# One block end moved: three maximum units go from the first stage into attention, three score products the other way

### What does this kernel compute?

```python
xn = _layernorm(x)
q, k = _apply_rope(q, cos, sin), _apply_rope(k, cos, sin)
scores = jnp.einsum('bhqd,bhkd->bhqk', q, k)
scores = jnp.where(causal, -jnp.inf, scores)
attn = jax.nn.softmax(scores / sqrt(D), axis=-1)
out = jnp.einsum('bhqk,bhkd->bhqd', attn, v)
x = x + out @ wo.T + bo + binarized_ffn(xn)
# the second layer (a gated cumulative mean and an FFN with 4-bit weights) follows
```

### Which lines change?

The first stage and the blocks after it use one PSUM tensor instead of one each. The last three of item 1's eight units leave the first stage; they are put ahead of the units already placed behind the first three score blocks of attention, one in each. The first stage's last two units (numbers 11 and 12) use banks 2 and 0. Behind them TensorE now makes the first three score blocks of item 0, in banks 4, 5 and 7, and attention leaves these out. The turning of item 1's maxima waits for its units in attention.

```diff
+    return {"ps": ctx.enter_context(nc.psum_tensor("kept_ps", [P, 8, CW], F32)), "score_ready": sem("score_ready"),
...
         def max_bank(i):
 
+            if i >= AFTER_BLOCKS:
+                return 2 if i % 2 else 0
             return 6 if i < ALONE or i % 2 else 4
...
                 elif i == ALONE:
                     pe.wait_ge(stack_copied, stacks_copied(1, 2))
+                elif i < AFTER_BLOCKS:
+                    pe.wait_ge(max_done, i - 1)
+                elif i == AFTER_BLOCKS:
+                    pe.wait_ge(mt_done, 1)
+                elif i == AFTER_BLOCKS + 1:
+                    pe.wait_ge(bin_added, 4)
                 else:
                     pe.wait_ge(max_done, i - 1)
...
+            def first_scores():
+                pe.wait_ge(shift_in, 32)
+                pe.wait_ge(max_done, AFTER_BLOCKS)
+                for i in range(FIRST_SCORES):
+                    nc.tensor.matmul(ps[:, BANKS_S[i], :], ks[:, i % 2, 0, 0:P], qs[:, i // 2, 0:CW],
+                                     start=True, stop=True).then_inc(kept["score_ready"], 1)
...
             for i in range(11, len(EARLY_UNITS)):
                 max_unit(i)
+            first_scores()
...
-EARLY_UNITS = [(n, u) for n in range(2) for u in max_units(n)]
+ALL_EARLY = [(n, u) for n in range(2) for u in max_units(n)]
+AFTER_BLOCKS, LATE = 11, 3
+EARLY_UNITS = ALL_EARLY[:-LATE]
+for at, late in zip([(0, 0, 0), (0, 0, 1), (0, 0, 2)], ALL_EARLY[-LATE:]):
+    PLACED.setdefault(at, []).insert(0, late)
+BANKS_S, FIRST_SCORES = (4, 5, 7), 3
...
-                if n >= 2:
-                    pe.wait_ge(mm_done, n - 1)
+                pe.wait_ge(mm_done, n)
...
-                        nc.tensor.matmul(ps[:, score_bank(u), off:CW], ks[:, i % 2, g, kt * P:kt * P + P],
-                                         qs[:, 2 * g + i // 2, c * CW + off:c * CW + CW],
-                                         start=True, stop=True).then_inc(score_ready, 1)
+                        if u >= FIRST_SCORES:
+                            nc.tensor.matmul(ps[:, score_bank(u), off:CW], ks[:, i % 2, g, kt * P:kt * P + P],
+                                             qs[:, 2 * g + i // 2, c * CW + off:c * CW + CW],
+                                             start=True, stop=True).then_inc(score_ready, 1)
...
                 if (qt, pair, k0) == (TC * c, 0, 0) and n > 2:
-                    dve.wait_ge(mm_done, n - 2)
+                    dve.wait_ge(mm_done, n - 1)
```

More of the change, by code:

```diff
@@ L90, in sem @@
         return ctx.enter_context(nc.semaphore("kept_" + name))
-    return {"ident": sb("ident", [P, P]), "identb": sb("identb", [P, P], BF16), "future": sb("future", [P, P], BF16),
+    return {"ps": ctx.enter_context(nc.psum_tensor("kept_ps", [P, 8, CW], F32)), "score_ready": sem("score_ready"),
+            "ident": sb("ident", [P, P]), "identb": sb("identb", [P, P], BF16), "future": sb("future", [P, P], BF16),
             "prefix": sb("prefix", [P, 2]),
@@ L143, in phase_a1 @@
         vt = sb("vt", [P, 2, CW])
-        ps = ctx.enter_context(nc.psum_tensor("a_ps", [P, 8, CW], F32))
+        ps = kept["ps"]
         wabs_out = sb("wabs_out", [P, KE, E])
@@ L449, in max_rows @@
             def max_rows():
-                pe.wait_ge(max_done, len(EARLY_UNITS) // 2)
+                pe.wait_ge(max_done, len(max_units(0)))
                 pe.wait_ge(stack_copied, stacks_copied(1, 2) - 1)
@@ L968, in phase_a2 @@
         ah, al = (early["ah"], sb("ah", [P, KE, CW], F32R)), (early["al"], sb("al", [P, KE, CW], F32R))
-        ps = ctx.enter_context(nc.psum_tensor("t_ps", [P, 8, CW], F32))
-        BANKS_S, BANK_O = (4, 5, 7), 6
+        ps = kept["ps"]
+        BANK_O = 6
         columns = ps[:, 4:6, :]
@@ L975, in phase_a2 @@
         shift_in = [sem(f"shift_in{i}") for i in range(2)]
-        score_ready, exp_done, causal_done, pv_done = sem("score_ready"), sem("exp_done"), sem("causal_done"), sem("pv_done")
+        score_ready, exp_done, causal_done, pv_done = kept["score_ready"], sem("exp_done"), sem("causal_done"), sem("pv_done")
         norm, (at_done, al_done) = sem("norm"), (early[n] for n in ("at_done", "al_done"))
@@ L1308, in phase_b @@
         sums, carry = sb("sums", [P, 2, KE]), sb("carry", [P, 2, KE])
-        ps = ctx.enter_context(nc.psum_tensor("b_ps", [P, 8, CW], F32))
+        ps = kept["ps"]
         BANK_UG, BANK_OUT = 2, 6
```

### Where does the old version spend its time?

How to read it: one execution, slowest core, us unless ns; L and a number is a source line. 1 busy time by engine, 2 the same in 40 slices (tenths; PEclk the granted TensorE clock), 3 DMA queues, 4 the chain that set the end, 5 groups by cost and what they waited for, 6 DMA issues and landing times. The chain is left out here.

```text
span 356.7 us, 4721 instructions; the slowest of 8 cores (352.3 to 356.7 us)
## 1 busy us (share of the span) xinstructions
PE 317.1 (89%) x1782; PEld 222.7 (62%) x1782; DVE 241.5 (68%) x327; ACT 185.0 (52%) x329; POOL 113.8 (32%) x110
## 2 busy tenths in 40 slices
PE   0697978789999999979999784999999999999996
PEld 0475756464655655635544443878877886888885
DVE  5887536778897686875535989699757899921113
ACT  1449552044678586747876752355159922163221
POOL 5333210002262411713402566329113033055330
PEclk9998989879999999989999996899999999999999
DMA  6700000030000101001220100323131220011001
GB/s 176 244 0 1 2 0 2 24 125 3 2 2 0 62 0 37 24 1 44 64 74 1 45 17 14 88 62 83 53 111 51 61 74 0 0 24 36 0 2 59
DMA packets 9966, 14.86 MB, mean 42 GB/s; under 512 B 2356, under 2 KB 5176, under 8 KB 9944
## 3 DMA queue, kind: packets, MB, share of 16 engines
q1 hardware_dynamic: 9944, 14.57, 14.2%
HBM read 13.97 MB, written 0.52 MB: 41 GB/s over the span
## 5 line engine op out<-in xcount | busy, mean ns | idle before, releaser
L676 DVE TENSOR_REDUCE kept_mx<-t_ps 128x2 f32<-128x1024 f32 x64 | 62.6, 1019 | 20.9 <-PE t_ps L661 19.6
L1078 ACT ACTIVATE t_pr<-t_ps 128x512 f32<-128x512 f32 (+3 forms) x128 | 49.5, 438 | 43.9 <-PE t_ps L1150 42.2
L1150 PE MATMUL t_ps<-kept_qs,kept_ks 128*128 128x512 f32 (+3 forms) x192 | 62.0, 391 | 5.0 <-ACT t_pr L1078 2.1
L1043 POOL TENSOR_SCALAR_AFFINE_SELECT t_pr<-t_pr 128x512 f32<-128x512 f32 x32 | 21.5, 672 | 98.9 <-ACT t_pr L1078 98.9
L661 PE MATMUL t_ps<-kept_ks,kept_qs 128*128 128x512 f32 (+3 forms) x160 | 48.6, 387 | 4.7 <-DVE kept_mx L676 4.6
L1150 PEld LDWEIGHTS t_ps<-kept_qs,kept_ks 128*128 128x128 f32 x192 | 34.8, 193 | 27.3 <-ACT t_pr L1078 15.8
L1075 ACT ACTIVATE t_pr<-t_ps,kept_prefix 128x512 f32<-128x512 f32 x64 | 39.3, 690 | 12.9 <-PE t_ps L1150 12.5
L1602 DVE TENSOR_TENSOR b_gg<-b_ps,b_gg 128x512 f32<-128x512 f32 x24 | 16.3, 680 | 39.1 <-ACT b_gg L1405 39.1
L661 PEld LDWEIGHTS t_ps<-kept_ks,kept_qs 128*128 128x128 f32 x160 | 28.4, 200 | 22.9 <-DVE kept_mx L676 17.7
L1134 PE MATMUL t_ps<-t_pr,kept_vv 128*32 128x512 f32 (+3 forms) x384 | 40.9, 498 | 1.8 <-POOL t_pr L1043 1.5
L1405 ACT ACTIVATE b_gg<-b_ps 128x512 f32<-128x512 f32 x24 | 14.3, 596 | 35.4 <-PE b_ps L57 35.3
(11 more groups left out here) (219 smaller groups left out, 635.7 us busy)
## 6 DMA issues: line engine op xcount, KB each, us to landing
early_stage<-in_w_swiglu SPq DMA_DIRECT2D x4, 512.0 KB, 4.1
early_stage<-in_gu_codes SPq DMA_DIRECT2D x8, 256.0 KB, 2.6
early_stage<-in_gu_scales SPq DMA_DIRECT2D x64, 32.0 KB, 2.0
a_xb<-in_x SPq DMA_DIRECT2D x2, 512.0 KB, 8.1
early_stage<-in_dn_codes SPq DMA_DIRECT2D x4, 256.0 KB, 2.6
early_stage<-in_dn_scales SPq DMA_DIRECT2D x32, 32.0 KB, 2.1
b_raw_out<-in_w_out SPq DMA_DIRECT2D x2, 512.0 KB, 4.0
a_raw<-in_w SPq DMA_DIRECT2D x1, 960.0 KB, 8.8
```

What stands on the lines that cost most here:

```text
L676: return nc.vector.tensor_reduce(dst, scores, AX_X, ALU.max)
L1043: nc.gpsimd.affine_select(out=d, in_=d, compare_op=ALU.is_ge, fill=0.0, base=0, pattern=[[0, G], [1, P]], channel_multiplier=-1)\
L1078: nc.scalar.activation(pr[:, k % P_SLOTS, i, off:CW], ps[:, score_bank(G * k + i), off:CW], ACT.Exp, scale=float(D) ** -0.5).then_inc(exp_ ...
L1150: nc.tensor.matmul(ps[:, score_bank(u), off:CW], ks[:, i % 2, g, kt * P:kt * P + P], qs[:, 2 * g + i // 2, c * CW + off:c * CW + CW], star ...
```

### How fast was the old version?

| what | value |
| --- | --- |
| median of 3 runs | 357.84 us |
| time of the profiled execution | 358.47 us |
| its span, slowest core | 356.7 us (cores 352.3 to 356.7) |
| TensorE matmul busy | 317.1 us, 89% |
| VectorE busy | 241.5 us, 68% |
| ScalarE busy | 185.0 us, 52% |
| TensorE's mean granted clock on this core | 0.960 |

### What did the forecast say?

It took TensorE and VectorE together to bound the block end: attention starts about 3.0 us earlier, three moved units cost 3.4 us of VectorE, leaving 2.0 us gained at the fourth score block; likeliest 356.0 us, range 354.4 to 358.0 us.

### Faster or slower?

About level: a run takes 0.36% less time than it did.

The kernel with the change takes 357.41 us (median of 20 runs, 356.52 to 358.59); the kernel before takes 358.63 us as the median of 20 runs (357.84 us was the median of the first three of these). The ratio is 0.9964, with a 95% interval of 0.9952 to 0.9975: a gain of 1.3 us, or 0.36%.

A forecast was written before the change was run, and what follows sets the result against it.

The forecast's parts named there:

- 2.0 us gained by the fourth score block: Early attention: fourth score block near 72.3 us instead of 74.30, if TensorE keeps its full clock, so 2.0 us gained.
- The sum: Way to the fourth score block: 6.5 us of reductions and 0.7 us for first products, which run about 1.3 us ahead.
- The first stage ends 3.0 us earlier: End of first stage: two of five reductions left, ending near 66.0 us; attention begins near 66.4, about 3.0 us earlier.
- The price of the moved units, 3.4 us of VectorE's time: In attention: the three moved units cost VectorE 0.96 + 2 x 1.22 = 3.4 us more.
- The fourth score block 5.9 us into attention: Early attention: start near 66.4 us, fourth score block near 72.3 us, behind seven units instead of four.
- The seven reductions: Units ahead of the fourth score block: 3.4 us and two pairs at 1.56 us, 6.5 us of VectorE reductions.
- The clock stays at 2.4 GHz at 2 in 3: Block end into attention: TensorE's idle stretch shrinks from 1.8 to some 0.5 us, keeping full clock, at about 2 in 3.
- The gain stays to the end: Behind the fourth block: VectorE nearly full through item 2's units, then TensorE full; gain stays except a few tenths.

### Why was the prediction right and wrong?

Times are taken from two events on each core: the *first copy*, ScalarE's copy of item 0's row of maxima near the end of the first stage, and the *second copy*, that of item 1's row in attention. The *tail* runs from the first copy to the start of attention, the *opening* from there to the second copy.

**Main cause of the measured outcome.** The kernel gained 0.36% (0.25 to 0.48%), 1.3 us, because TensorE now begins attention at 2.4 GHz and keeps it for the first 6 us at least. The kernel before leaves TensorE idle for 1.8 us at the end of the first stage, and on all eight cores the granted clock falls to 0.50 within 3 us of attention's start. It is not that work was taken away: tail and opening took 17.47 us in the kernel before, as the mean of its eight cores, and 16.40 us in the changed one. With nothing moved, and only eleven unused products of 256 columns in TensorE's idle stretch, they took 16.16 us, with the granted clock at 1.00 on all eight cores, and the kernel gained 0.42% (0.23 to 0.61%). The moved work by itself brings next to nothing: where the clock stays at 1.00, the change makes the tail 2.97 us shorter (8.39 to 5.42 us) and the opening 2.91 us longer (7.77 to 10.68 us).

What in the change keeps the clock is less clear than that the clock is the cause. TensorE is idle for 0.56 us at the stage's end with the change, and the clock fell on five of eight cores, 6 us into attention. With the three units moved and the score blocks left in attention it is idle for 1.31 us there, and the clock fell on none; with only the score blocks moved, 1.10 us, and it fell on five. So the length of the idle stretch alone doesn't order these kernels, and no run separates it from the waits that follow.

The Trainium skill, "TensorE: Matmul & The Clock Gate", section "What's actually happening", puts it as "the default state is throttled, and activity releases the throttle". The trace agrees: products whose results nobody reads were enough to hold 2.4 GHz on eight of eight cores.

**Direction and range.** The prediction said 356.0 us, 0.51% below 357.84 us, within 354.4 to 358.0 us. The direction was right and 357.41 us lies in the range, but the gain was forecast 1.4 times too large (0.51% against 0.36%), and the likeliest class (faster by over 0.5%, at 0.50) was not the one that came. The 357.84 us it started from was the median of three runs; over 20 runs it is 358.63 us, and from there the forecast 356.0 us would be a gain of 2.6 us, twice the measured one.

**The step that failed: 2.0 us gained by the fourth score block.** The sum let attention start 3.0 us earlier and its fourth score block come 5.9 us behind that start, where the kernel before takes 4.9 us on its slowest core. On the slowest cores the gain at this block was 1.3 us (first copy to fourth block: 13.3 us before, 12.0 us after). Two terms were too small, the way to the fourth block and the clock, and the gain's source was misread; they follow one by one.

**The first stage ends 3.0 us earlier: right.** Measured 2.98 us. Of the two reductions left behind VectorE's add, the second unit's products did wait 0.42 us for that add, and the three score products fitted beside its reduction.

**The price of the moved units, 3.4 us of VectorE's time: right in kind, read wrongly.** With only the first 128 keys of these units reduced and the others left out, VectorE had 2.2 us less to do and the opening was 1.67 us shorter. At full clock the units lengthen the opening by 3.16 us, from 7.52 us with only the score blocks moved to 10.68 us with both moved, and shorten the tail by 3.31 us. The prediction set its 2.0 us of gain against a fourth score block that the kernel before had made at half clock; so it took into one number what the moved units bring (0.1 us) and what the clock gives back, and never asked what filling the gap alone would do. The sum held no wrong duration there, but at full clock the 3.0 us which it gives as the source of the gain are paid back but for 0.1 us.

**The fourth score block 5.9 us into attention: this term was mis-sized.** It came after 6.50 us on the changed kernel's cores at full clock, and after 73.72 - 67.12 = 6.60 us on its slowest; with the clock held up by unused products it was 6.49 to 6.51 us on all eight. The seven reductions were summed without gaps to 6.5 us; by themselves they take 6.7 us, and from the first's start to the last's end it was 7.0 us, as VectorE waited 0.49 us for products behind its fourth reduction. TensorE gets the banks back one by one, and may start a wide unit only when the reduction of the unit two before is done.

**The clock stays at 2.4 GHz at 2 in 3: this step failed on most cores.** The fall within 3 us of attention's start was gone, as forecast. But on five of eight cores, the slowest among them, the clock fell some 6 us into attention, after a stretch in which TensorE had waited for four reductions in turn; that made the opening 11.17 instead of 10.68 us. With sixteen unused products in these waits no core fell. So of the 2.0 us, 0.6 us went in the fourth block's term and 0.5 us in this one; 0.3 us came back that the sum had left out, as at full clock the way from the fourth block to the second copy takes 4.2 us where the slowest core of the kernel before needs 4.5 us. That leaves the 1.2 us which the slowest cores show (17.82 us before, 16.59 us after).

**The gain stays to the end: right on the slowest cores, in doubt on the average one.** Behind the second copy both kernels take the same 11.45 us to the end of item 2's maxima, and their slowest cores 274.6 and 274.9 us to the last product. The mean span of a core, over all executions but outliers, is 354.2 us with the change; that of the kernel before is 354.9 and 354.8 us, in two other batches of executions. So an average core gained some 0.6 to 0.7 us, less than the 1.07 us which the mean of tail and opening gives in the profiled executions.

**Open.** Further on, near 152 us, TensorE waits 2.2 us for VectorE, in both kernels. On some cores the clock falls after it, and the rest of the kernel, from the second copy to the last product, then takes 274.6 to 274.9 us instead of 273.1 to 273.3 us. In the profiled executions it fell on five of eight cores before and on all eight after; on all eight where only the units had been moved, and where only the score blocks had been moved and the gap behind them filled; on six of eight where the clock had been held up in the opening, by fillers in the change or in the kernel before; on three of eight where only the score blocks had been moved, or the moved units reduced in part. Three cores more at 1.6 us each would be 0.6 us on the mean of eight, an estimate that would cover what the average core is short of. It also fits that with only the units moved the mean core gained 0.5 us (354.4 against 354.9 us), where tail and opening gave 1.15 us. But there is one profile of each kernel, and no run changed only this later wait, so whether the change brings the later falls isn't shown.

### What carries over to other kernels?

Before moving work off a block's end, ask at which clock TensorE runs behind it, and try the cheapest thing first: unused products in the idle stretch, in a bank that is free. When a change shortens an idle stretch of TensorE, compare the work at equal clock before crediting the move; here 3.0 us saved and 2.9 us paid looked like a gain of 1.3 us. And a stretch where TensorE and VectorE hand each other two pairs of banks can be longer than the sum of the busier one: here 7.0 us for 6.7 us of reductions.

### What did the hardware show that was not expected?

- The same wait is followed by a fall of the clock on some cores and not on others. With only the three score blocks moved, TensorE is idle for 1.1 us at the block's end; three cores kept the full clock and five lost it 1.5 to 2.7 us into attention, two of them for longer than the other three, and the opening took 7.5 to 9.2 us by that alone. The wait of 2.2 us near 152 us did the same. Core 0 of the kernel before, which kept its clock there, and core 4, which lost it:

```profile
core 0: us, PE busy (x) PEld busy (x) DVE busy (x) ACT busy (x) POOL busy (x), PEclk, DMA share, GB/s
...
152.00:154.00 2.00, 0.14 (x1) 0.14 (x2) 2.00 (x3) 0.00 (x0) 0.00 (x0) 1.00 0.00 0
154.00:156.00 2.00, 2.00 (x10) 1.32 (x10) 2.00 (x3) 1.13 (x2) 0.00 (x0) 1.00 0.00 0
```

```profile
core 4: us, PE busy (x) PEld busy (x) DVE busy (x) ACT busy (x) POOL busy (x), PEclk, DMA share, GB/s
...
152.00:154.00 2.00, 0.65 (x8) 0.00 (x0) 1.97 (x3) 0.84 (x2) 0.68 (x1) 1.00 0.00 0
154.00:156.00 2.00, 1.13 (x3) 0.93 (x4) 1.68 (x2) 0.00 (x0) 0.00 (x0) 0.62 0.00 0
```

- The clock can fall without a long wait. In the change's opening TensorE's longest wait ahead of the fall is 0.72 us, and the clock still fell on five cores; with the units moved but the score blocks left in attention, so that three more products stand in this stretch, it fell on none, though the idle stretch ahead of attention was 1.31 us instead of 0.56 us.
